# Turning the last 64 columns of the experts' rows once, with two evacuations to the two halves of the partitions

### What does this kernel compute?

```python
xn2 = _layernorm(x, norm2_w, norm2_b).reshape(-1, C)        # 3328 rows of 192
logits = xn2 @ w_gate
top_vals, top_idx = jax.lax.top_k(logits, TOPK)             # 2 of 8 experts
gates = jax.nn.softmax(top_vals, axis=-1)
...
def body(acc, p):
    w1, bb1, w2, bb2, g = p                                 # w1 192 x 768, w2 768 x 192
    h = jax.nn.gelu(xn2 @ w1 + bb1, approximate=False)
    return (acc + g[:, None] * (h @ w2 + bb2), None)
```

### What does the change do?

The last 64 columns of each 128 rows are turned by one transpose instead of two matmuls against the identity, into partitions 0 to 63 alone. ScalarE evacuates the first 128 columns as before; the last 64 it evacuates twice, each time from partitions 0 to 63, once to the lower and once to the upper half of xf's partitions.

```diff
                 for a in range(2):
                     pe.transpose(turned(0)[:, a * 128:(a + 1) * 128], xt[v % 2][:, a, 0:128], ident[:])
                 for a in range(2):
-                    for side in range(2):
-                        last = pe.matmul(turned(1)[64 * side:64 * side + 64, a * 128:(a + 1) * 128],
-                                         xt[v % 2][:, a, 128:E], ident[:], start=True, stop=True)
+                    last = pe.transpose(turned(1)[0:64, a * 128:(a + 1) * 128], xt[v % 2][:, a, 128:E], ident[:])
                 last.then_inc(xT_mm, 1)
...
-                for h in range(2):
-                    last = act.activation(xf[u][:, h, :], turned(h), ACT.Identity,
-                                          scale=ln2[:, 0, h:h + 1], bias=ln2[:, 1, h:h + 1])
+                act.activation(xf[u][:, 0, :], turned(0), ACT.Identity, scale=ln2[:, 0, 0:1], bias=ln2[:, 1, 0:1])
+                for side in range(2):
+                    last = act.activation(xf[u][64 * side:64 * side + 64, 1, :], turned(1)[0:64], ACT.Identity,
+                                          scale=ln2[0:64, 0, 1:2], bias=ln2[0:64, 1, 1:2])
                 last.then_inc(xf_done, 1)
```

### Where does the old version spend its time?

The page is one execution under the profiler, slowest core; times in us unless marked ns, Lnnn a source line. Parts: engine busy times, 40 slices in busy tenths (PEclk is TensorE's granted clock), DMA queues, the critical chain, the costliest instruction groups (busy, mean ns, idle before and its releaser), DMA issues.

```text
span 1755.7 us, 33310 instructions
## 1 busy us (share of the span) xinstructions
PE 1413.1 (80%) x11529; PEld 878.7 (50%) x11529; DVE 1351.8 (77%) x1706; ACT 975.3 (56%) x2013; POOL 605.4 (34%) x647
## 2 busy tenths in 40 slices
PE   3778878788888878885699999489998119999995
PEld 1333433343333434332575557466678117888884
DVE  2999998999979999994538996816755407888884
ACT  1578776887678777775034545147852015555551
POOL 0222332223222322332206664028831742333333
PEclk9988988998878989896699996789976559999998
DMA  3343443434333443432042331054415332333333
GB/s 115 92 115 103 105 121 89 109 107 121 103 95 102 114 111 100 115 93 50 3 101 46 59 61 28 1 117 74 79 24 224 103 122 48 57 57 57 57 57 84
DMA packets 132435, 149.97 MB, mean 85 GB/s; under 512 B 19991, under 2 KB 117089, under 8 KB 132129
## 3 DMA queue, kind: packets, MB, share of 16 engines
q1 hardware_dynamic: 107777, 115.02, 24.4%
q0 software_dynamic: 24544, 33.41, 10.6%
HBM read 83.85 MB, written 23.66 MB: 61 GB/s over the span
## 4 chain that ended last, share of the span: by engine, by line
PE 48%; DVE 32%; issue 7%; POOL 4%; ACT 4%; DMA 2%; SPq 2%; POOLq 0%; DVEq 0%; ACTq 0%
DVE acc L1261 29%; PE ps L794 8%; PE ps L924 5%; PE ps L944 5%; PE ps L843 4%; PE ps L649 4%; POOL sorted_x L601 3%; PE ps L928 3%; PE ps L810 2%; PE ps L822 2%; PE ps L945 2%; PE ps L704 2%; PE ps L831 2%; PE ps L668 1%; PE ps L673 1%
## 5 line engine op out<-in xcount | busy, mean ns | idle before, releaser
L1261 DVE SCALAR_TENSOR_TENSOR acc<-g,wdw,acc 128x1936 f32<-128x1936 f32 (+1 forms) x320 | 741.7, 2326 | 36.3 <-ACT acc L975 26.4
L431 POOL DMA_DIRECT2D patches<-g x392 | 217.5, 587 | 605.5 <-ACT g L998 584.6
L649 PE MATMUL ps<-xin,w 45*64 45x384 f32 x2880 | 256.1, 508 | 38.1 <-DMA xin<-in_windows_dram 29.3
L585 POOL TENSOR_TENSOR kbd<-qkT,headmask 96x624 f32<-96x624 f32 x128 | 213.0, 1694 | 199.9 <-ACTq L1084 108.0
L668 PE MATMUL ps<-acc,wpw 64*64 64x384 f32 x960 | 139.4, 651 | 127.4 <-ACT acc L983 110.1
L649 PEld LDWEIGHTS ps<-xin,w 45*64 45x64 f32 x2880 | 124.9, 139 | 162.9 <-issue 87.0
L970 ACT ACTIVATE g<-ps,sb 128x768 f32<-128x768 f32 x120 | 119.2, 993 | 124.6 <-PE ps L649 124.3
L616 POOL DMA_INDIRECT sums<-yt,dest x66 | 105.3, 1595 | 208.8 <-DVE yt L1467 176.6
L998 ACT ACTIVATE g<-ps,bpw 128x192 f32<-128x192 f32 x480 | 155.5, 441 | 15.8 <-PE ps L673 15.0
L686 PE MATMUL ps<-patches,w 96*64 96x432 f32 (+1 forms) x608 | 138.0, 526 | 15.1 <-DMA patches<-g 8.6
L668 PEld LDWEIGHTS ps<-acc,wpw 64*64 64x64 f32 x960 | 48.8, 179 | 200.7 <-issue 194.1
(11 more groups left out here) (147 smaller groups left out, 2196.4 us busy)
## 6 DMA issues: line engine op xcount, KB each, us to landing
xin<-in_windows_dram SPq DMA_DIRECT2D x160, 236.2 KB
patches<-g SPq DMA_DIRECT2D x392, 54.0 KB
patches<-g POOLq DMA_DIRECT2D x392, 54.0 KB, 3.0
vrep<-all_values SPq DMA_DIRECT2D x64, 312.0 KB
W<-in_W_dram SPq DMA_DIRECT2D x16, 576.0 KB, 11.0
xt<-sorted_x SPq DMA_DIRECT2D x33, 194.0 KB, 2.6
all_values<-XS SPq DMA_DIRECT2D x26, 192.0 KB, 2.0
b2e<-in_L_ffn_b_dram SPq DMA_DIRECT2D x33, 96.0 KB, 2.8
```

The lines of the kernel that those rows point to most:

```text
L431: eng.dma_start(patches[k % 2][:, h, r, :], g3[k % 2][row0:row0 + C1, r // RH2, :, :]).then_inc((q_loaded if h else p_loaded)[k % 2], 16)
L585: last = pool.tensor_tensor(kbd[sub % 2][:, h].rearrange("p j (g k) -> p j g k", g=6), bc(keys4, 2, 6), bc(bc(headmask[:], 1, 4), 3, NTOK) ...
L649: last = pe.matmul(rowsof(64 * h, 64, 4 * j + 2 * side, 2), w0[rows, dx, :], xin[k % 2][rows, h, 2 * j:2 * j + 2, dx * BI:dx * BI + ROW], ...
L1261: ins = dve.scalar_tensor_tensor(o, src, w, o, ALU.mult, ALU.add)
```

### What were the times without the change?

| what | value |
| --- | --- |
| time, median of 3 runs | 1754.79 us (1751.92 to 1757.48) |
| profiled execution, its own time | 1757.5 us |
| span of the profile | 1755.7 us |
| TensorE matmul busy, whole span | 1413.1 us (80%) |
| VectorE busy | 1351.8 us (77%) |
| ScalarE busy | 975.3 us (56%) |
| matmuls that turn the last 64 columns (L910), in the whole span | 264, from 1434.8 to 1715.2 us |
| who waited for them | ScalarE's evacuation L1181, 32 times, 63.8 us |

### Did it help?

Faster: a run takes 0.54% less time than it did.

| | before | after |
| --- | --- | --- |
| median | 1754.79 us (7 runs, 1750.08 to 1760.55) | 1745.74 us (7 runs, 1739.44 to 1747.76) |
| ratio | | 0.9946, 95% interval 0.992 to 0.9972 |
| profiled execution, its own time and span | 1757.5, 1755.7 us | 1740.7, 1738.9 us |
| first turn of the experts to the end of the span | 1434.2 to 1755.7: 321.5 us | 1428.8 to 1738.9: 310.1 us |
| period of a tile | 8.70 us | 8.36 us |

The kernel is 5 to 14 us faster (the ends of the interval). The two profiled spans differ by 16.8 us; 5.4 us of that was there before the first expert tile (1434.2 against 1428.8), in code that the change doesn't touch, and the seven runs of one kernel differ by 8 to 10 us. The stretch of the experts is 11.4 us shorter, and 33 tiles at 8.70 - 8.36 us make 11.2.

A forecast was written before the change was run, and what follows sets the result against it. TensorE, busy 130.00 of 130 us, was taken to bound the experts' stretch. Saving 0.25 to 0.42 us in each of 33 tiles, with the third evacuation hidden, gave 8 to 14 us, middle 11: 1744.5 us, range 1739 to 1752.

The forecast's parts named there:

- The stretch of the experts is bound by TensorE, so what leaves its queue comes off the end: Expert tiles: TensorE busy 130.00 of 130 us, so removed work shortens the 8.70 us tile if evacuations stay hidden.
- Eight passes become two, because a transpose takes one and an f32 matmul two: Turn of the last 64 columns: passes at 0.05 us become two at 0.08, saving 0.25 us a tile.
- The gaps: Around the last 64 columns' turn: 0.17 us behind it kept; if the one ahead goes too, 0.42 us saved a tile.
- The third evacuation is hidden, with about 0.2 us to spare, at worst 0.1 us lost: ScalarE: three evacuations end near 1604.04, needed at 1604.3 before banks 0 and 1; a partial miss costs 0.1 us a tile.
- The way to a slower kernel: Evacuations or hand-over take 0.7 us more than counted, TensorE stalls 0.5 us a tile, about 1761 us; slower had chance 0.04.

### Why was the prediction right in its time, and where its steps missed?

The forecast was 1744.5 us, a saving of 8 to 14 us, from 33 tiles that each lose 0.25 to 0.42 us of TensorE time. Measured were 1745.74 us and 0.34 us a tile. Two of its steps missed, in opposite directions and by nearly the same amount, so the time was met in part by luck.

The main cause of the gain is that the last 64 columns are turned by transposes. Turned once by f32 matmul with the identity, with the same three evacuations, a tile took 8.72 us and the kernel 1752.21, no different from before; by transposes a tile took 8.36 us and the kernel 1745.74. Without the third evacuation they are worth still more, 8.14 us a tile.

**The stretch of the experts is bound by TensorE, so what leaves its queue comes off the end: right.** With the transposes alone, and two evacuations as before (the kernel then leaves out the upper half of those columns), a tile took 8.14 us in place of 8.70, and the kernel 1738.28 us; 33 x 0.56 is 18.5 us, against 17.2 between the medians (1755.48 for the kernel before, measured beside it).

**Eight passes become two, because a transpose takes one and an f32 matmul two: right in the count, wrong in what it stood for.** A pass is one load of weights with its matmul. The forecast took a matmul pass for 0.05 us and a transpose for 0.08, from 0.08 to 0.09 for those of the first 128 columns. The two loads of these took 0.23 us in the trace of the kernel before, 0.115 each. Both kinds take about 0.105: after the change the two transposes load from 1598.06 and W1 from 1598.27, and four matmul passes load in 0.41. Before, matmuls to the two halves of the partitions ran side by side, so that eight passes took the time of four: turned once by an f32 matmul, with half the passes, those columns took the same 0.58 us to W1's first load, and the kernel 1752.21 us (ratio to before 0.9996, 0.9975 to 1.0016). "Turned once" by itself gained nothing that these runs can tell. The Trainium skill, "TensorEngine Tiling (Array Packing)", section Key Properties, states that different tiles can execute LdWeights and Matmul in parallel. The pairs of loads in the trace of the kernel before, two at 1601.81 and two at 1601.87, agree.

**The gaps: the one ahead of W1 was kept in the sum, and it went.** The kernel before has two gaps of 0.17 us without loads in each tile, ahead of the turn of the last 64 columns and behind it. The forecast let the first perhaps go and kept the second. Both went. Loads of the first 128 columns, the last 64 and W1 now follow at 1597.85, 1598.06 and 1598.27, without idle time. Turning by an f32 matmul of 64 columns, even only into the lower half, had both gaps. So the turn became 0.99 - 0.42 = 0.57 us shorter, where the forecast had 0.25 to 0.42: 0.21 us for two pass times fewer, 0.34 for the two gaps, and 0.02 that is left over. The gaps are the larger part. The same page of the Trainium skill, "TensorEngine Tiling (Array Packing)", says in Key Properties that changing the tiling mode drains TensorE, and in Restrictions that column tiling disables transpose mode for FP32 input. By those, f32 transposes of 64 columns would run untiled and nothing would have to drain. The gaps in these traces fit that, but no run shows the tiling mode, so this reason for the gaps is argued and not shown.

**The third evacuation is hidden, with about 0.2 us to spare, at worst 0.1 us lost: the step that failed.** The forecast's own times, 1604.04 and 1604.3, are nearer 0.3 apart. Measured, it costs 0.22 us a tile, 7.3 us in all: with the third evacuation taken out of the changed kernel, the period fell from 8.36 to 8.14 us. The margin was wrong in three main terms. The matmuls of banks 0 and 1 are due 1.73 us after W1's first load, not 1.86: the 2.79 us that the chain of waits gives for the twelve passes held the gap ahead of them, and the passes themselves take 2.59. The third evacuation adds 0.57 us, not 0.5. And above all, as the gap ahead of W1 went, W1 started sooner against the end of the turn that the evacuations wait for: they start 0.31 us behind its first load, where they started 0.12 behind. With the change they end 0.31 + 1.59 = 1.90 us behind that load, and the load that waits for them goes at 1.95, 0.22 late. Alone, beside the matmuls of before, the third evacuation cost 0.03 us a tile and 1752.4 us in all (ratio 0.9993).

**The sum.** 0.57 saved, 0.22 given back: 0.35 by the loads, 0.34 by the period. The forecast's 0.33, the middle of 0.25 and 0.42, came of a gain that was 0.24 too small and a cost of 0.22 that was left out.

**The way to a slower kernel** was longer evacuations that stall TensorE by more than it saves. Its mechanism is real, for TensorE did wait in each tile, but with three evacuations it cost less than the turn saved. Only when they were cut into four, 2.28 us in place of 1.59, did a tile take 9.06 us, more than the 8.70 of before, and the kernel 1760.8 in its one run.

### What carries over to other kernels?

Turn f32 data by a transpose rather than by a matmul with the identity, for the pass count and for the gaps that 64-column matmuls had on both sides here; count neighbouring matmuls into different halves of the output partitions as one before crediting yourself with removing one of them. When a gap ahead of a consumer goes, every wait behind it comes due that much sooner: work out its slack again from the loads, since a chain piece that covers several passes can lose a gap and gain a wait and look unchanged.

### What did the runs show of the hardware?

- An f32 transpose against the 128 columns of the identity takes about 0.105 us at a granted clock of 1.00, as long as one pass of an f32 matmul with them; the gain over the matmul is the second pass, and the gaps. The Trainium skill, "TensorE: Matmul & The Clock Gate", Terms, calls transpose mode 4x faster for FP32; here, with 64 columns turned once by matmul and by transpose, the passes went from 4 to 2 and their loads from 0.41 to 0.22 us, so by the measurement the transposes are about 2x faster than the f32 matmul with the identity.
- Two evacuations of 128 partitions in a row start 0.46 us apart (1.02 - 0.56), and two of 64 partitions 0.56 to 0.58, though each lasts 0.56 alone in both forms: the smaller ones are not cheaper, and back to back they are dearer.
- TensorE's busy share tells nothing of the 0.22 us wait: it reads 250.00 of 250 us after, from 1450 to 1700 us, because the modelled matmuls overlap it. The loads' row shows it (0.35 idle, `<-ACT xf L1180`).
